# State scan: GpSimd in place of VectorE makes the edge sum's one-hots and copies its weight columns

**Profiler page.** The page is one execution under the profiler, slowest core; times in us unless marked ns, Lnnn a source line. Parts: engine busy times, 40 slices in busy tenths (PEclk is TensorE's granted clock), DMA queues, the critical chain, the costliest instruction groups (busy, mean ns, idle before and its releaser), DMA issues. The chain is left out here.

```text
span 9787.1 us, 89453 instructions
## 1 busy us (share of the span) xinstructions
PE 6513.8 (67%) x25974; PEld 4055.6 (41%) x25974; DVE 5142.0 (53%) x10498; ACT 2739.2 (28%) x6145; POOL 3650.5 (37%) x3646
## 2 busy tenths in 40 slices
PE   6848587798577467479965545755844777437766
PEld 6824233344455334257743333433442333213344
DVE  7832476223788554621167555454665888543221
ACT  0112100222355133112224422321234555123311
POOL 2635576001277267220144745741021555100111
PEclk5569655899799665689977866566867999768878
DMA  4200233100377333124433334320030222210022
GB/s 110 69 5 11 66 103 92 40 30 27 112 205 203 82 104 103 31 85 168 141 93 97 103 75 132 103 56 16 34 101 20 73 68 68 70 46 4 8 73 75
DMA packets 440686, 758.50 MB, mean 78 GB/s; under 512 B 172573, under 2 KB 268795, under 8 KB 437521
## 3 DMA queue, kind: packets, MB, share of 16 engines
q0 software_dynamic: 182080, 437.26, 16.4%
q1 hardware_dynamic: 239987, 295.32, 9.5%
q10 hardware_dynamic: 18136, 20.19, 0.6%
HBM read 669.59 MB, written 82.56 MB: 77 GB/s over the span
## 5 line engine op out<-in xcount | busy, mean ns | idle before, releaser
L2488 POOL DMA_INDIRECT R<-table,edges x1248 | 1224.7, 981 | 606.3 <-issue 300.0
L2540 DVE TENSOR_TENSOR acc<-acc,PS 125x256 f32 (+3 forms) x1664 | 705.9, 424 | 769.7 <-PE PS L2557 660.0
L2557 PE MATMUL PS<-R,hot 128*125 128x256 f32 (+1 forms) x1664 | 806.3, 615 | 234.3 <-ACT R L2500 68.2
L2557 PEld LDWEIGHTS PS<-R,hot 128*125 128x125 f32 x1664 | 400.1, 281 | 639.6 <-DMA R<-table,edges 254.1
L2500 ACT ACTIVATE R<-R,TW 128x128 f32<-128x128 f32 (+1 forms) x1248 | 493.4, 431 | 549.9 <-DMA R<-table,edges 547.7
L2308 PE MATMUL PS<-S,hotT 125*128 125x100 bf16 (+1 forms) x6240 | 353.9, 216 | 424.7 <-DVE hotT L2415 413.3
L131 POOL TENSOR_TENSOR sqs<-sq 128x448 f32<-128x448 f32 x105 | 119.5, 1138 | 1320.6 <-ACT sq L163 1310.3
L2488 POOL DMA_INDIRECT xx<-table,edges x416 | 421.2, 1012 | 357.7 <-PE PS L2557 287.8
L1791 POOL DMA_INDIRECT sorted_edges<-edge_rows,edge_place x391 | 402.8, 1030 | 319.6 <-DVE edge_place L2029 114.0
L2555 PE MATMUL PS<-R,hot 128*125 128x258 f32 x1664 | 412.9, 399 | 140.4 <-DVE acc L2538 128.7
L2308 PEld LDWEIGHTS PS<-S,hotT 125*128 125x128 bf16 x6240 | 307.1, 111 | 472.2 <-DVE hotT L2415 385.6
(11 more groups left out here) (725 smaller groups left out, 13649.9 us busy)
## 6 DMA issues: line engine op xcount, KB each, us to landing
rowb<-slo_row SPq DMA_DIRECT2D x260, 250.0 KB
W<-in_L_ffn_W1p SPq DMA_DIRECT2D x32, 1024.0 KB
W<-in_L_ffn_W2p SPq DMA_DIRECT2D x32, 1024.0 KB
near<-dst_row SPq DMA_DIRECT2D x98, 256.0 KB
R<-table,edges POOLq DMA_INDIRECT x1248, 2.8
W<-in_L_ffn_w SPq DMA_DIRECT2D x16, 1024.0 KB
hib<-hi_mask SPq DMA_DIRECT2D x260, 50.0 KB, 6.1
g<-gate_rows POOLq DMA_DIRECT2D x8, 1568.0 KB
```

What stands on the lines that cost most here:

```text
L2488: pool.indirect_dma_start(self.R[:, u, 0:self.W], None, self.table[:, :], bass.IndirectOffsetOnAxis(ap=self.G.edges[:, g, 0:1], axis=0)).t ...
L2540: v.tensor_tensor(to, to, self.G.PS[0:P, self.bank + k, 0:self.WH], ALU.add).then_inc(self.put, 1)
L2557: mm = pe.matmul(self.G.PS[0:P, self.bank + k, 0:self.WH], hot, self.R[:, u, :], start=True, stop=True)
```

**Timings so far.**

| what | value |
|---|---|
| time, median of 3 runs | 9793.49 us (9787.41 to 9797.02) |
| profiled execution, its own time | 9788.87 us |
| its span in the trace | 9787.1 us |
| VectorE busy, 7560 to 7900 us | 301.61 of 340 us |
| TensorE busy, 7560 to 7900 us | 256.70 of 340 us |
| GpSimd busy, 7560 to 7900 us | 195.67 of 340 us |
| granted TensorE clock, 7560 to 7900 us | 0.95 |
| first and last scan start | 7552.8 and 8388.7 us |

**Computes.**

```python
# edge sum
proj = (x @ gat_w.T).reshape(n, NH, FOUT)                 # 4 heads of 64
e = leaky_relu(s_src[src] + s_tgt[tgt], 0.2)
exp_e = jnp.exp(e - jnp.max(e))
denom = segment_sum(exp_e, tgt)
agg = segment_sum(proj[src] * attn[:, :, None], tgt)
# state scan, 16 states of 256 features
def step(h, t):
    dA_t, dBx_t, C_t = t
    h = dA_t * h + dBx_t
    return (h, h @ C_t)
_, y = lax.scan(step, zeros, (dA, dBx, Cm))
y = (y + xc * D_param) * silu(z)
```

**Patch.** In the state scan alone, GpSimd makes the one-hots, each tile by itself with a comparison against a scalar per partition, and copies the weight columns, a unit at a time. The first twelve one-hots stand ahead of the first gather; from gather 24 on, each gather is followed by the one-hot of the tile twelve before it. TensorE waits for one-hots and weight columns at each unit's first tile.

```diff
+    def one_hot(self, pool, g):
+        b = g // TB
+        if g % TB == 0 and b >= HB:
+            pool.wait_ge(self.summed, (b - HB + 1) * TB)
+        pool.tensor_scalar(self.hot[b % HB][:, g % TB, :], self.G.iota[:, :], self.G.edges[:, g, 2:3].bitcast(F32), None,
+                           ALU.is_equal).then_inc(self.hot_done, 1)
+
+    def put_tails(self, eng, b):
+        g = b * TB
+        u = g % self.slots
+        if g >= self.slots:
+            eng.wait_ge(self.summed, g + TB - self.slots)
+        eng.tensor_copy(self.R[:, u:u + TB, self.W:self.WH], self.TW[:, g:g + TB, :]).then_inc(self.tails, 1)
...
     def scale(self, v, b):
...
-        if g >= self.slots:
-            v.wait_ge(self.summed, g + TB - self.slots)
-        v.tensor_copy(self.R[:, u:u + TB, self.W:self.WH], self.TW[:, g:g + TB, :]).then_inc(self.tails, 1)
+        if not self.pool_made:
+            self.put_tails(v, b)
...
     def tensor(self, pe, g):
...
+        if g % TB == 0 and self.pool_made:
+            pe.wait_ge(self.hot_done, (b + 1) * TB)
+            pe.wait_ge(self.tails, b + 1)
...
                 pool.memset(acc[:, :, :], 0.0).then_inc(acc_clear, 1)
+                for g in range(HB * TB):
+                    sums.one_hot(pool, g)
                 for g in range(ET):
                     sums.gather(pool, g)
+                    if g >= 2 * HB * TB:
+                        sums.one_hot(pool, g - HB * TB)
+                    if g % TB == TB - 1:
+                        sums.put_tails(pool, g // TB)
+                for g in range(ET - HB * TB, ET):
+                    sums.one_hot(pool, g)
...
                 v.wait_ge(acc_clear, 1)
-                sums.one_hots(v, 0)
-                sums.one_hots(v, 1)
                 to = sums.targets(nc, 0)
...
                     read_out(m)
-                    if m + 2 < NB:
-                        sums.one_hots(v, m + 2)
```

More of the change, by code:

```diff
@@ L2463, with __init__ @@
 class EdgeSums:
-    def __init__(self, G, s, table, W, H, TW, acc, slots, room=None, bank=0, banks=None, split=None):
+    def __init__(self, G, s, table, W, H, TW, acc, slots, room=None, bank=0, banks=None, split=None, pool_made=False):
         self.G, self.table, self.W, self.H, self.TW, self.acc, self.slots = G, table, W, H, TW, acc, slots
@@ L2470, in __init__ @@
         self.wide = self.WH > 512
-        self.bank = bank
+        self.bank, self.pool_made = bank, pool_made
         self.banks = banks or (3 if self.wide else 5)
@@ L3237, in beside @@
         def beside(stage):
-            return EdgeSums(G, stage, table, W, H, TW, acc, 20, room, bank=6, banks=2, split=1)
+            return EdgeSums(G, stage, table, W, H, TW, acc, 20, room, bank=6, banks=2, split=1, pool_made=True)
         with Stage(nc) as s2:
```

**Outcome.** The edit cost 1.2% of the run time.

The changed kernel takes 9908.87 us (9898.78 to 9918.82, 6 runs) against 9793.58 us for the kernel before in 6 runs: a ratio of 1.0118, 95% interval 1.0105 to 1.0131. It is about 115 us slower.

The account below looks back on a forecast made before the run. The prediction took the state scan's loop through TensorE, 0.08 us behind VectorE, as the bound: -8 us won and +4 us at the start, no change that counts, 9790 us, 8 times in 10 between 9770 and 9828.

Parts of the forecast that it names:

- VectorE's saving: State scan: one one-hot group and one weight copy per unit leave VectorE; about 8 us of it can be won.
- TensorE's leg of the loop: State scan: read-out releases TensorE, whose tile VectorE's addition awaits; only 0.08 us behind in being the limit, times 104 units.
- A unit at a lowered clock: State scan, units with a low clock: nothing is won there.
- VectorE's own pace: State scan: if VectorE alone set the pace, 0.85 us per unit, about 85 us, would be won; not believed.
- A one-hot costs GpSimd 0.35 to 0.45 us: State scan: estimated from a simple 128x125 operation of 0.293 us; with the copy 1.6 to 2.1 us per unit.
- 2.8 us of waiting: GpSimd's gathers waited 287.8 us for TensorE, 2.8 us per unit; the moved work fits, with little to spare.
- The strongest way to slower: State scan: one-hots of 0.75 us, 3.25 us per unit, exceed 2.8; GpSimd sets the pace, about 9840 us; slower: 0.24.
- The one-hots ahead of the first gather: Start of the state scan: twelve one-hots delay the first unit by about 4 us, since VectorE waits for the gathers.

**Why the prediction was wrong.**

The forecast was 9790 us, no change; the kernel takes 9908.87 us. The main cause: GpSimd became the engine that sets the unit's pace, because VectorE's scans, which read two operands from SBUF, slow GpSimd's instructions beside them. With the scans replaced by products that take VectorE as long and read one operand from PSUM, and all else as in the change, the ratio to the kernel before fell from 1.0118 to 1.0008; with products that read both from SBUF it was 1.0071.

- **VectorE's saving is worth little, since TensorE's leg of the loop is 0.08 us behind.** The mechanism was right. With VectorE rid of one-hots and copies and the one-hots left out, an undisturbed unit (TensorE's granted clock at 1.00, no chunk's end) went from 7.03 to 6.97 us, and VectorE waited 0.50 us for TensorE in it. The size was low: some 25 us by the ratio of 0.9974, 15 by the medians, and not 8. The forecast gave nothing to longer units: those at the chunks' ends won about 6 us, and about 10 us came from fewer units at a lowered clock, which may be chance. A unit at a lowered clock kept its 8.66 us, as forecast. VectorE's own pace would have given 88.
- **A one-hot costs GpSimd 0.35 to 0.45 us, so 1.6 to 2.1 us per unit fit into 2.8 us of waiting.** This step failed. The price was taken from a conversion of 128x125 elements, 0.293 us; the comparison of the same size took 0.63 us undisturbed. That alone would still have fitted: 4 x 0.63 + 0.20 = 2.7 us, and with the products that read PSUM, where a one-hot took 0.635 us, it did. The waiting of 2.8 us is a mean over all units: in the trace before it was about 1.6 us in an undisturbed unit and 8.8 in the longest at the chunks' ends. The mean counts as GpSimd may gather up to 20 tiles ahead; in the change at least two units after each chunk's end ran at 6.97 us, or 8.67 at a lowered clock, before the pace fell back. What the step left out is that the price depends on VectorE: beside half a microsecond or more of an instruction with two SBUF operands one-hots took 1.40 us, and over all of them 0.80. It also took the gathers' price as given; they went from 1.01 to 1.13 us. Per unit GpSimd got 4 x 0.796 + 0.292 + 4 x 0.124 = 3.97 us more, for 2.84 us of waiting (287.8 us in 405 gathers, four of them a unit). The 1.13 us too many stand against 1.06 us by which the mean unit grew (7.77 to 8.83), of which 0.09 us belong to one long wait near the start.
- **The strongest way to slower: one-hots of 0.75 us make GpSimd the pace, 9840 us.** GpSimd did set the pace, and a one-hot took 0.80 us on average. That this is near 0.75 is luck: the prediction gave no reason for that price, and the cause, VectorE's scans beside the one-hots, was not in it. The time fell short mostly by the gathers, which slowed as well. Half of the one-hots on GpSimd with the copies cost nothing that can be seen (ratio 0.9998), which shows a limit and not a price per piece.
- **The one-hots ahead of the first gather cost 4 us.** The first scan came 6.2 us later: right in kind, low for the same price of the one-hot. A second delay was left out: the thirteenth one-hot stands behind 25 gathers, TensorE waited 8.66 us for the fourth unit's one-hots, and one unit took 16.65 us instead of 7.03. The start thus cost about 16 of the 115 us.

The copies, which alone cost nothing, were worth 54 us on top of the one-hots, where 104 of 0.29 us are 30. Without them one-hots took 0.70 us on average instead of 0.80, as fewer started early in a scan; that it was the shorter unit that moved them is read from the traces, not tried.

**What to carry to other kernels.**

Work moved to an engine with idle time is free up to a limit; compare the work per round with the waiting per round, and take the price of the very instruction, in the place where it will stand, not that of a cheaper relative. Before GpSimd gets work beside VectorE, look at what VectorE reads there: instructions with one operand in PSUM left GpSimd alone, while half a microsecond or more of a scan or another instruction with two SBUF operands took a one-hot from 0.63 to 1.40 us on average. And relief for the busiest engine is worth what the next leg of the loop leaves: here 0.06 us of 0.85 per undisturbed unit. Look at the first rounds too: about 16 of the 115 us were lost there once, through the place of the first one-hots in GpSimd's order.

**What the runs showed of the hardware.**

- A comparison on GpSimd of 128x125 elements against a scalar per partition took 0.63 us alone and up to 1.54 us beside VectorE's instructions with two SBUF operands; a copy of 128x16 took 0.20 us alone and 0.79 us on average beside half a microsecond or more of such work.
- The issue of a gather on GpSimd, which reads only a column of indices, slows as well: from 1.02 to 1.38 us on average.
- The one-hot waits for the scan that it finds running: 74 that started with more than 0.3 us of a scan left ended 0.39 to 0.42 us after it, while 16 that were running when a scan began took 0.63 us.
- VectorE hardly pays in this contention: its scans took 1.161 us on average in the changed kernel and 1.136 before.
- The idle time before a gather fell from 0.30 us behind another gather to 0.17 us behind a one-hot, which gave a small part of the cost back.
